# Mask and count tables of a graph layer: from one-hot matmuls to chained indirect DMAs

### Which function is being tuned?

```python
# layer 0: attention with 16 heads of 64
q = x @ wq.T + bq; k = x @ wk.T + bk; v = x @ wv.T + bv
q2 = q @ wiq.T + biq; k2 = k @ wik.T + bik; v2 = v @ wiv.T + biv      # split into heads
w = softplus(edge_type_weights)
mask = full((N, N), -inf)
mask = mask.at[src, dst].set(w[edge_type - 1])                        # the last edge of a pair stands
mask = mask.at[i, i].set(where(isneginf(diag), w[3], diag))
attn = softmax(q2 @ k2.T / 8 + mask)
x = layernorm(x + (attn @ v2) @ wo.T + bo)
# layer 1: relational graph convolution, 8 relations, and a gate
u = x @ root + bias
for r in range(8):
    sums = segment_sum(x[src] * (edge_type == r), dst)
    cnt  = segment_sum(edge_type == r, dst)
    u += (sums / max(cnt, 1)) @ weight[r]
z = concat(u, x) @ w_gate + b_gate
out = layernorm(x + tanh(u) * z + x * (1 - z))
```

### What does the change do?

Both tables are now kept in HBM. GpSimd clears them, and sends each group of 128 edges to its places with an indirect DMA (the mask as a plain write, the counts as an addition); every DMA waits until the one before it in the same table has landed. The keys are turned into places first, stored to HBM, and read back broadcast; VectorE compares them so that within a group of 128 a place is named once, and sends duplicates to spare places. The mask is read back before attention, the counts (4.7 MB) after it. One-hot matmuls, digits and their decoding go. VectorE makes the low parts of units 4 to 47, GpSimd those from unit 48 on. The places of 10 groups of 128 edges are released at a time.

```diff
+GROUPS = (0, 10, 20, 30, 40, EC)
+PER_TILE = 5
+MASK_FROM = 5
+COUNT_FROM = 16
+COUNT_BEHIND = 18
...
         # sync queue
-            for u in range(RING, RING + 2 * KEY_PIECES):
-                load(u, u % RING)
...
+            for u in range(U_WO + RING, U_ROOT):
+                load(u, u % RING)
+            sp.wait_ge(count_sent, 16 * EC)
+            sp.dma_start(a_hi[:, :].bitcast(F32), count_image).then_inc(a_loaded, 16)
...
         # GpSimd
-            with pool.Fori(1, U_WO // RING) as i:
-                for j in range(RING):
-                    split_lo(i * RING + j, j)
+            pool.wait_ge(rows_made, 3)
+            for k in range(2):
+                pool.dma_start(key_rows[k, :].rearrange("(c p) -> c p", p=P),
+                               erow_f[:, k * P:(k + 1) * P]).then_inc(rows_stored, 16)
+            pool.wait_ge(rows_stored, 2 * 16)
+            for k, rows, landed in ((0, key2, key2_loaded), (1, key3, key3_loaded)):
+                at = 0
+                for row in rows:
+                    pool.dma_start(row[:, :], key_rows[k, at:at + row.shape[1]].partition_broadcast(P)).then_inc(landed, 16)
+                    at += row.shape[1]
+                if k == 0:
+                    pool.wait_ge(absent_made, 1)
+                    pool.dma_start(mask_image, absent[:, :]).then_inc(mask_cleared, 16)
+            for r in range(R):
+                pool.dma_start(count_image[:, r * PAIRS:(r + 1) * PAIRS], nothing[:, :]).then_inc(count_cleared, 16)
+
+            def send_mask(c):
+
+                if c in GROUPS:
+                    pool.wait_ge(mask_placed, GROUPS.index(c) + 1)
+                if c == 0:
+                    pool.wait_ge(mask_cleared, 16)
+                else:
+                    pool.wait_ge(mask_sent, 16 * c)
+                g.indirect_dma_start(mask_table, bass.IndirectOffsetOnAxis(ap=place_at[:, c:c + 1], axis=0),
+                                     mask_value[:, c:c + 1], None).then_inc(mask_sent, 16)
+
+            def send_count(c):
+
+                if c in GROUPS:
+                    pool.wait_ge(count_placed, GROUPS.index(c) + 1)
+                if c == 0:
+                    pool.wait_ge(count_cleared, 16 * R)
+                else:
+                    pool.wait_ge(count_sent, 16 * c)
+                g.indirect_dma_start(count_table, bass.IndirectOffsetOnAxis(ap=place_at[:, EC + c:EC + c + 1], axis=0),
+                                     found[:, EC + c:EC + c + 1], None, compute_op=ALU.add).then_inc(count_sent, 16)
+
+            pool.wait_ge(value_made, 1)
+            for c in range(EC + COUNT_BEHIND):
+                if c < EC:
+                    send_mask(c)
+                if c >= COUNT_BEHIND:
+                    send_count(c - COUNT_BEHIND)
+                if c == EC - 1:
+                    pool.wait_ge(mask_sent, 16 * EC)
+                    pool.dma_start(mask[:, :], mask_image).then_inc(mask_loaded, 16)
+
+            pool.wait_ge(lo_split, U_WO)
             for j in range(RING - 1):
                 split_lo(U_WO + j, j)
...
         # VectorE
+            def next_lo(u):
+
+                v.wait_ge(lo_split, u)
+                v.wait_ge(hi_split, u + 1)
+                s = slice(u % RING * UNIT, (u % RING + 1) * UNIT)
+                d.tensor_tensor(w_lo[:, s], raw[:, s], w_hi[:, s], ALU.subtract).then_inc(lo_split, 1)
...
+            def find_same(row, key, n):
+
+                v.wait_ge(same_found, n + 1)
+                d.scalar_tensor_tensor(junk[:, :], row, cols[:, key:key + 1], same[:, :], ALU.is_equal, ALU.mult,
+                                       accum_out=found[:, key:key + 1]).then_inc(same_found, 1)
...
+            for u in range(U_V2):
+                take_tile(u)
+                next_lo(u + RING)
+                if u == 2:
+                    columns()
+                for k, row, first, loaded, pieces, placed in (
+                        (C_PAIR, key2_row, MASK_FROM, key2_loaded, len(key2), mask_placed),
+                        (C_PLACE, key3_row, COUNT_FROM, key3_loaded, len(key3), count_placed)):
+                    i = u - first
+                    if i == 0:
+                        v.wait_ge(loaded, 16 * pieces)
+                    if 0 <= i < EC // PER_TILE:
+                        c1 = EC if i == EC // PER_TILE - 1 else (i + 1) * PER_TILE
+                        for c in range(i * PER_TILE, c1):
+                            find_same(row(c), k + c, k + c)
+                        if c1 in GROUPS:
+                            place_group(k, GROUPS.index(c1) - 1, placed)
+            for u in range(U_V2 + RING, U_WO):
+                next_lo(u)
+
+            v.wait_ge(mask_loaded, 16)
...
-            for r in range(R):
-                if r >= DIGIT_SLOTS:
-                    v.wait_ge(digit_taken, r - DIGIT_SLOTS + 1)
-                b = r % DIGIT_SLOTS
-                d.tensor_scalar(one_digit[:, b * NT * N:(b + 1) * NT * N], digits[:, :], DIGIT_BITS * r,
-                                2 ** DIGIT_BITS - 1, ALU.logical_shift_right, ALU.bitwise_and)\
-                 .then_inc(digit_cut, 1)
...
         # TensorE
-            def chunk(n, slot, start, stop, first=4):
-
-                pe.wait_ge(oh_ready, (n + 1) * 2)
-                m = slice(slot * N, (slot + 1) * N)
-                for t in range(NT):
-                    last = mm(bank[first + t][:, 0:N], src_oh[:, slot * N + t * P:slot * N + (t + 1) * P],
-                              dst_oh[:, m], start=start, stop=stop)
-                last.then_inc(oh_used, 1)
...
+            with pe.Fori(KT // RING, 3 * KT // RING) as i:
                 for j in range(RING):
+                    pe.wait_ge(f_lo, i * RING + (j + 1))
+                    f_unit(i * RING + j, j, xt_hi, xt_lo, 0)
...
-            pe.wait_ge(counted_made, 1)
-            turn_x1(0)
...
+            pe.wait_ge(a_loaded, 16)
+            turn_x1(0)
+            for r in range(R // 2):
+                count(r, False)
```

More of the change, by code:

```diff
@@ L63 @@
 WARM_UP = 20
[L64 to L78, removed]
+GROUPS = (0, 10, 20, 30, 40, EC)
[3 more added lines that the diff above has]
+COUNT_BEHIND = 18
+LATER = 256.0
+EXACT = 4096.0
+PAIRS = NT * N
+PLACES = R * PAIRS
 ABSENT = -1e30
@@ L115, in build @@
         t1_lo = sb("t1_lo", 3 * ACTS, F32R, z1b)
[L116 to L119, removed]
+        early = z1b + 2 * ACTS * 4
+        erow_i = sb("erow_i", 4 * P, I32, early, EC)
+        erow_h = sb("erow_h", P, I32, early + 4 * P * 4, EC)
+        erow_a = sb("erow_a", P, F32, early + 5 * P * 4, EC)
+        erow_k = sb("erow_k", 2 * P, I32, early + 6 * P * 4, EC)
+        erow_f = sb("erow_f", 3 * P, F32, early + 8 * P * 4, EC)
+        no_diag = sb("no_diag", P, F32, early + 11 * P * 4)
+        nothing = sb("nothing", PAIRS, F32, z1 + 2 * ACTS * 4)
+        absent = sb("absent", PAIRS, F32, z1 + 2 * ACTS * 4 + PAIRS * 4)
         logit = sb("logit", 2 * NT * N, F32, z1)
@@ L138, in build @@
         fixed = sb("fixed", ACTS, F32, z1 + 2 * ACTS * 4)
[L140 to L152, removed]
+        KEY = ACTS // P
+        key2 = [sb("key2_a", KEY * P, F32, z2), sb("key2_b", KEY * P, F32, z2 + 2 * ACTS * 4),
+                sb("key2_c", (EC - 2 * KEY) * P, F32, z2 + 4 * ACTS * 4 + 3 * P * 4)]
+        key3 = [sb("key3_a", KEY * P, F32, z2 + ACTS * 4), sb("key3_b", (EC - KEY) * P, F32, z2 + 3 * ACTS * 4)]
         t2_hi = sb("t2_hi", 2 * ACTS, F32R, z2)
@@ L192, in build @@
         later = sb("later", P, F32)
[L193 to L201, removed]
+        same = sb("same", P, F32)
+        cols = sb("cols", 3 * EC, F32)
+        C_PAIR, C_PLACE, C_KIND = (i * EC for i in range(3))
+        spare_i = sb("spare_i", 2, I32)
+        spare = sb("spare", 2, F32)
+        to_spare = sb("to_spare", 2 * EC, F32)
+        found = sb("found", 2 * EC, F32)
+        moved = sb("moved", 2 * EC, F32)
+        place_at = sb("place_at", 2 * EC, I32)
+        mask_value = sb("mask_value", EC, F32)
+        kind_value = sb("kind_value", EC, F32)
+        most = sb("most", 1, F32)
         counted = sb("counted", 1, I32)
-        dup_junk = sb("dup_junk", P, F32)
+        junk = sb("junk", P, F32)
         bias_col = sb("bias_col", 6 * KT, F32)
@@ L229, in build @@
         small_loaded = sem("small_loaded")
-        keys_loaded = [sem(f"keys_loaded{c}") for c in range(KEY_PIECES)]
+        rows_made = sem("rows_made")
+        rows_stored = sem("rows_stored")
+        key2_loaded = sem("key2_loaded")
+        key3_loaded = sem("key3_loaded")
+        absent_made = sem("absent_made")
+        mask_cleared = sem("mask_cleared")
+        count_cleared = sem("count_cleared")
+        same_found = sem("same_found")
+        value_made = sem("value_made")
+        mask_placed = sem("mask_placed")
+        count_placed = sem("count_placed")
+        mask_sent = sem("mask_sent")
+        count_sent = sem("count_sent")
+        mask_loaded = sem("mask_loaded")
+        a_loaded = sem("a_loaded")
```

(195 more changed lines are left out.)

282 lines of the change are left out of this document (52 added, 230 removed).

### Where does the old version spend its time?

The page is one execution under the profiler, slowest core; times in us unless marked ns, Lnnn a source line. Parts: engine busy times, 40 slices in busy tenths (PEclk is TensorE's granted clock), DMA queues, the critical chain, the costliest instruction groups (busy, mean ns, idle before and its releaser), DMA issues.

```text
span 851.2 us, 11636 instructions
## 1 busy us (share of the span) xinstructions
PE 816.0 (96%) x4052; PEld 696.2 (82%) x4052; DVE 448.2 (53%) x820; ACT 304.1 (36%) x476; POOL 391.1 (46%) x212
## 2 busy tenths in 40 slices
PE   8987999899999999996999999999999999999996
PEld 7975988778888788885878888888888888887875
DVE  5279788675789788577682222222222222223776
ACT  5422222222223687655622233332222223323422
POOL 3733343433438534254564444444444444445761
PEclk9989999999999799997999999999999999999999
DMA  9922233313222000522243333333223233333321
GB/s 344 391 80 80 68 99 99 100 51 99 94 79 99 1 2 1 198 76 100 77 148 99 101 107 104 107 99 99 99 99 99 99 103 106 110 101 124 103 71 74
DMA packets 24283, 89.12 MB, mean 105 GB/s; under 512 B 2947, under 2 KB 2947, under 8 KB 24118
## 3 DMA queue, kind: packets, MB, share of 16 engines
q1 hardware_dynamic: 24246, 88.62, 30.3%
HBM read 87.03 MB, written 1.57 MB: 104 GB/s over the span
## 4 chain that ended last, share of the span: by engine, by line
PE 83%; DVE 10%; issue 2%; ACT 2%; DMA 1%; POOL 1%; DVEq 0%; SPq 0%; ACTq 0%; POOLq 0%
PE bank L1052 23%; PE bank L1054 22%; PE bank L1053 22%; PE bank L1337 4%; PE bank L1094 4%; PE bank L1334 4%; PE bank L1157 2%; DVE src_oh L742 2%; DVE dup_junk L733 2%; DVE dst_oh L744 2%; DVE one_digit L884 1%; DMA raw<-weights 1%; PE bank L1276 1%; DVE key_row L723 1%; POOL w_lo L408 1%
## 5 line engine op out<-in xcount | busy, mean ns | idle before, releaser
L408 POOL TENSOR_TENSOR w_lo<-raw,w_hi 128x1024 fp32r<-128x1024 f32 x141 | 356.6, 2534 | 393.2 <-ACT w_hi L490 316.8
L490 ACT ACTIVATE w_hi<-raw 128x1024 fp32r<-128x1024 f32 x104 | 109.8, 1056 | 196.4 <-PE bank L1054 196.4
L1054 PE MATMUL bank<-w_hi,mean_lo 128*128 128x512 f32 x384 | 150.6, 392 | 0.0
L1052 PE MATMUL bank<-w_hi,mean_hi 128*128 128x512 f32 x384 | 149.6, 390 | 1.0 <-DVE mean_lo L1006 1.0
L1053 PE MATMUL bank<-w_lo,mean_hi 128*128 128x512 f32 x384 | 150.5, 392 | 0.0
L1003 DVE TENSOR_TENSOR bank<-bank,rcount 128x384 f32<-128x384 f32 x64 | 36.3, 567 | 213.9 <-PE bank L1337 213.6
L1052 PEld LDWEIGHTS bank<-w_hi,mean_hi 128*128 128x128 f32 x384 | 72.2, 188 | 15.3 <-DVE mean_lo L1006 1.2
L1054 PEld LDWEIGHTS bank<-w_hi,mean_lo 128*128 128x128 f32 x384 | 72.0, 188 | 15.2
L1053 PEld LDWEIGHTS bank<-w_lo,mean_hi 128*128 128x128 f32 x384 | 72.0, 188 | 13.8
L1094 PE MATMUL bank<-dst_oh,src_oh 128*128 128x384 bf16 x306 | 59.3, 334 | 14.1 <-DVE dst_oh L744 13.8
L1052 PE MATMUL bank<-xt_hi,w_hi 128*128 128x384 f32 x192 | 68.0, 354 | 1.6 <-issue 1.4
(11 more groups left out here) (167 smaller groups left out, 1527.8 us busy)
## 6 DMA issues: line engine op xcount, KB each, us to landing
raw<-weights SPq DMA_DIRECT2D x144, 512.0 KB, 3.3
key_src<-keys_src SPq DMA_DIRECT2D x4, 816.0 KB, 9.1
key_dst<-keys_dst SPq DMA_DIRECT2D x4, 816.0 KB, 9.3
xt_raw<-x_t SPq DMA_DIRECT2D x4, 384.0 KB, 5.3
x<-x_nat SPq DMA_DIRECT2D x1, 1536.0 KB, 6.4
out_dram<-result SPq DMA_DIRECT2D x6, 256.0 KB, 2.0
row_bias<-bo SPq DMA_DIRECT2D x1, 512.0 KB, 7.2
row_bias<-bias SPq DMA_DIRECT2D x1, 512.0 KB, 4.4
```

The lines of the kernel that those rows point to most:

```text
L408: g.tensor_tensor(w_lo[:, s], raw[:, s], w_hi[:, s], ALU.subtract).then_inc(lo_split, 1)
L490: a.activation(w_hi[:, s], raw[:, s], ACT.Copy).then_inc(hi_split, 1)
L1052: mm(dst, l_hi, r_hi, start=start, stop=False)
L1054: return mm(dst, l_lo, r_hi, start=False, stop=stop)
```

### How fast was the old version?

| | before |
|---|---|
| median of 3 runs, us | 851.35 |
| profiled execution, span, us | 851.2 |
| TensorE busy, us (share of the span) | 816.0 (96%) |
| VectorE busy, us | 448.2 (53%) |
| ScalarE busy, us | 304.1 (36%) |
| GpSimd busy, us | 391.1 (46%) |
| DMA moved, MB | 89.12 |
| chain that ended last: PE / DVE / issue | 83% / 10% / 2% |

### Did it help?

Slower: a run takes 5.6% more time than it did.

The changed kernel takes 898.01 us (median of 4 runs, 897.34 to 899.37) against 850.62 for the kernel before, run beside it (848.79 to 853.07): ratio 1.0556, 95% interval 1.0534 to 1.0578, so 47 us slower.

A forecast was written before the change was run, and what follows sets the result against it. TensorE sets the order up to the first softmax, with at most 72 us to win, but GpSimd's serial chain limits it: 46 + 69 x 2.9 + 8 = 254, so 32 us remain and 851 - 32 = 819 us, range 775 to 890.

The forecast's parts named there:

- At most 72 us are to be won without the one-hot matmuls: TensorE up to the first softmax: 239 us spent on what would take 40 x 4.17 = 167.
- GpSimd's chain decides, and the end comes as late as its softmax product: GpSimd before attention: chain plus 8 us of low parts ends at 254, so 32 of 72 us remain.
- the digit work that went after attention: After attention: removing the digit work was counted as no gain.
- A step takes 2.9 us, between a plain store's 2.0 and a load's 3.3: GpSimd's 69 indirect-DMA steps: 2.9 us likeliest; at 2.0 all 72 us are won, at 3.3 some 4.
- the forecast of 819: Whole kernel: 851 - 32 = 819 us, range 775 to 890; faster was given 0.58.
- The chain starts at 46 us: GpSimd's chain start, once ten rows are compared: 11 us plus seven units plus the compares.
- VectorE's compares, 0.85 us each before, may exceed a unit unless that mean held stalls: VectorE, five compares a unit beside 1.24 us low parts: too long at 0.85, unless GpSimd's passes stalled them.
- About 2.0 us of fixed cost for a DMA that GpSimd issues: GpSimd's chain steps, by the skill page's fixed cost: the sum would be 779 us; no row showed it.
- On the other side: a step of 4 us, 895 us: GpSimd's chain, strongest slower case: 46 + 276 + 8 = 330, 43 us late, 895; slower overall had 0.37.

### Why was the prediction wrong?

The main cause: the tables' chain of 69 dependent steps on GpSimd takes 4.0 us a step and holds the attention until 333 us. With all sends left out the kernel takes 781.5 us, with them 898.0: 116 us, against 70 us that the rest of the change wins (851 to 781.5). With the mask's sends alone it takes 822.0, so they cost 40 of the 116 and the counts' sends 76.

- *At most 72 us are to be won without the one-hot matmuls.* Right. Without the sends the kernel took 781.5 us, 70 less; a unit took 4.16 us and the logits started at 211.0 instead of 279.7.
- *GpSimd's chain decides, and the end comes as late as its softmax product.* Right. In seven kernels the time from the first product to the end differs by under 4 us, whatever came before; the digit work that went after attention was put at nothing, and all that changed there makes 1.6 us net:

| kernel | first product, us | span, us | difference |
|---|---|---|---|
| before | 286.5 | 851.2 | 564.7 |
| changed | 333.2 | 896.3 | 563.1 |
| no sends | 217.8 | 779.7 | 561.9 |
| masks only | 259.3 | 820.3 | 561.0 |
| last 18 counts among the heads | 278.0 | 842.4 | 564.4 |
| count clears from ScalarE's queue | 324.0 | 888.1 | 564.1 |
| 16 of 128 partitions of units 4 to 47 loaded | 302.1 | 865.9 | 563.8 |

- *A step takes 2.9 us, between a plain store's 2.0 and a load's 3.3.* This is the step that failed. It measured 4.0 on average (276 us for 69), 76 of the 79 us by which the forecast of 819 missed. Against 2.9 a step, the first send, which landed after 21.3 us, cost some 18 us more; the 17 masks sent alone beside the weight loads, at 4.02, 19; the 33 pairs of a mask and a count, at 3.82, 30; the last 18 counts, at 3.36, 8. With the weight loads over, a mask step takes 2.43 (0.97 issue, the rest landing), but a count step 3.36 and a pair 3.41. So the load's 3.3 was no upper end even there: the bounds came from plain DMAs, and no row had one that adds. Beside the weight loads a mask step took 4.02, and 2.81 with seven eighths of those bytes left out. The pairs, at 4.39 beside the loads, still took 3.98 with the lighter loads, while units ran; the trace shows their sends held by VectorE's subtractions there, which no run took away, so that part stays open.
- *The chain starts at 46 us.* It started at 50.9, and its first send took 21.3 us to land behind the clears in GpSimd's own queue, which the sum didn't have. With the clears on ScalarE's queue, all landed before it was issued, it took 5.6 us, but the keys came later and the kernel gained only 10 us (888.25).
- *VectorE's compares, 0.85 us each before, may exceed a unit unless that mean held stalls.* It did: they now take 0.35 us each and 0.08 for the sum, and the units went at 4.16. Before the change a compare beside GpSimd's subtraction took 2.37 us (at 92.04), the one ahead of it 0.35 (at 91.65). The Trainium skill's page "SBUF — State Buffer" (Summary: rules for kernel authors) says that a VectorE operation with two SBUF inputs and a GpSimd operation that reads SBUF block each other: the second to start waits until the first has finished. The trace agrees: that compare ended 0.15 us after GpSimd's subtraction. By the trace, too, a count send beside VectorE's subtraction took 2.49 us instead of 1.57 (at 142.53, in the kernel with the lighter loads).
- *About 2.0 us of fixed cost for a DMA that GpSimd issues, by the page "DMA: Bandwidth & Descriptors" (Anatomy of one DMA) of the Trainium skill, would give 779.* The shortest mask send landed 2.1 us after its issue, so the trace agrees for a quiet send; the median in the changed kernel was 3.6, and there the measurement decides.
- *On the other side: a step of 4 us, 895 us.* That is the size that came (4.0 us, 898), for a different reason in part: it was argued from the scattered elements and the addition. With the weight loads over, a mask send of 128 scattered elements took 2.43 a step; the addition cost 0.6 us more issue and made a step 0.9 longer (3.36). But the masks, which add nothing, went at 4.0 too beside the loads, and the 21.3 us of the first send are in the mean. That the two sums agree is in part luck.

TensorE waits twice. Its first 60.7 us, ahead of the first scores, are the chain itself: the mask is read back only when its last send has landed, from 266.84 us on. Its 50 us wait for the first softmax product comes from GpSimd's order alone: the last 18 count sends stood ahead of it and were needed only later. With them put behind the products of the heads, one each, the same work took 845.58 us, 6.6 us less than the kernel before the change, run beside it (ratio 0.9928, 0.9903 to 0.9953), which is under 1%.

### What carries over to other kernels?

Price a chain of dependent DMAs by its landing in the stretch where it will run, beside the traffic that is there, and multiply by the number of steps before looking at the work it replaces: 69 x 4.0 us outweighed 72 us of TensorE. An engine that issues a chain and waits for each landing is lost to everything behind it in its queue, so what is needed late goes behind what is needed soon; that order alone was worth 52 us here. And look at what lies ahead of the first link in the same queue.

### What did the runs show of the hardware?

- A mask send (128 elements of 4 bytes) kept GpSimd 0.97 us and landed 2.1 us after its start at the least; one step after another went at 2.43 us once the weight loads were over, and at 4.02 beside them. With addition the issue took 1.55 to 1.57 us and a step 3.36.
- Eight clears of 576 KB ahead of it in the same queue held a send for 21.3 us (50.94 to 72.24), while weight loads of 512 KB in another queue landed in 4.1 to 8.3. Issued from ScalarE's queue the clears had landed before the send, which then took 5.6, but they slowed the key reads from 13.9 to 20.0.
- TensorE's granted clock was 0.50 from 272 to 284 us, with matmuls in all 12.0 us of it, after TensorE had stood for 60.7 us. That is the lower of its two levels, 1.2 GHz. In this stretch it cost nothing, since the matmuls were done by 284 and the first product waited for GpSimd until 333.
